# A two-layer sequence kernel: last gate by exponential and reciprocal, attention shares turned whole, two folded chunks

**Trace summary.** One profiled execution on the slowest core, in us unless ns is written; L12 is line 12 of the kernel. 1 busy time (PEld: TensorE's weight loads), 2 busy tenths in 40 slices (PEclk: granted clock), 3 DMA queues, 4 the chain that ended last, 5 costly groups with the idle time before them and its releaser, 6 DMA issues.

```text
span 218.3 us, 4289 instructions
## 1 busy us (share of the span) xinstructions
PE 205.2 (94%) x1653; PEld 101.5 (46%) x1658; DVE 188.3 (86%) x319; ACT 180.8 (83%) x310; POOL 0.2 (0%) x4
## 2 busy tenths in 40 slices
PE   8999999999999999999987997899999999999981
PEld 8464444444445444334422474456655584543320
DVE  2599999999799999999889999987887789789662
ACT  2647299949899999999879797589789998999984
POOL 0000000000000000000000000000000000000000
PEclk9999999999999999999999999999999999999999
DMA  7950203303001603010431210002101020212353
GB/s 161 312 208 1 86 14 97 97 2 98 2 0 46 196 0 96 1 51 1 146 96 48 53 51 32 19 4 99 42 9 51 3 79 24 96 53 96 113 195 125
DMA packets 17260, 15.86 MB, mean 73 GB/s; under 512 B 3380, under 2 KB 13256, under 8 KB 17240
## 3 DMA queue, kind: packets, MB, share of 16 engines
q1 hardware_dynamic: 16424, 15.38, 22.6%
q10 hardware_dynamic: 816, 0.21, 0.4%
HBM read 13.41 MB, written 2.17 MB: 71 GB/s over the span
## 4 chain that ended last, share of the span: by engine, by line
PE 57%; DVE 20%; ACT 19%; DMA 2%; issue 1%; SPq 0%; DVEq 0%
PE psum L310 57%; ACT silu_z L668 3%; ACT silu_z L666 3%; ACT silu_z L655 3%; DVE c_gate L899 2%; ACT L578 2%; DVE c_gate L904 2%; DMA silu_z<-norm_rows_kept 2%; DVE xconv L887 1%; DVE decay L891 1%; ACT L576 1%; DVE state L846 1%; DVE xconv L873 1%; ACT state L714 1%; DVE state L930 1%
## 5 line engine op out<-in xcount | busy, mean ns | idle before, releaser
L310 PE MATMUL psum<-xconv,comb 128*128 128x512 f32 x64 | 28.9, 599 | 0.0
L310 PE MATMUL psum<-xT,w_in 128*128 128x512 f32 (+1 forms) x56 | 25.0, 582 | 0.0
L823 DVE SCALAR_TENSOR_TENSOR state<-xp,vec,state 128x512 f32<-128x512 f32 x30 | 20.3, 746 | 2.7 <-ACT state L605 2.7
L310 PE MATMUL psum<-silu_z,mean_w 128*32 128x128 f32 (+1 forms) x190 | 20.3, 322 | 2.4 <-ACT silu_z L655 2.2
L310 PE MATMUL psum<-xT,decay 128*128 128x512 f32 x48 | 21.4, 597 | 0.0
L846 DVE TENSOR_TENSOR_SCAN state<-decay,state 128x1040 f32<-128x1040 f32 x8 | 18.6, 2325 | 0.8
L310 PEld LDWEIGHTS psum<-xconv,comb 128*128 128x128 f32 x64 | 11.8, 190 | 14.2 <-issue 14.2
L310 PE MATMUL psum<-state,w 128*128 128x512 f32 x32 | 17.4, 666 | 0.7 <-DVE state L869 0.7
L310 PE MATMUL psum<-c_gate,w 128*128 128x512 f32 x32 | 17.0, 624 | 0.2
L310 PE MATMUL psum<-xconv,w 128*128 128x512 f32 x32 | 16.6, 612 | 0.4 <-DVE xconv L953 0.4
L666 ACT ACTIVATE silu_z<-psum,eps 128x128 f32<-128x128 f32 (+1 forms) x32 | 15.1, 473 | 1.4 <-PE psum L310 1.1
(11 more groups left out here) (121 smaller groups left out, 394.6 us busy)
## 6 DMA issues: line engine op xcount, KB each, us to landing
silu_z<-norm_rows_kept SPq DMA_DIRECT2D x21, 256.0 KB, 3.2
b_gate<-gate_rows_kept SPq DMA_DIRECT2D x8, 256.0 KB, 3.3
c_gate<-gate_rows_kept SPq DMA_DIRECT2D x8, 256.0 KB, 3.8
out_t<-c_gate SPq DMA_DIRECT2D x8, 256.0 KB, 2.0
xT<-x_t SPq DMA_DIRECT2D x1, 1536.0 KB, 9.3
w<-weights SPq DMA_DIRECT2D x1, 576.0 KB, 8.8
w<-weights SPq DMA_DIRECT2D x1, 512.0 KB, 4.5
norm_rows_kept<-silu_z SPq DMA_DIRECT2D x21, 2.0 KB
```

The source lines that it names most:

```text
L310: return nc.tensor.matmul(out, lhs_t, rhs, start=first, stop=last, skip_group_check=open_group)
L823: stt(out=part, in0=xp[:, at % 2, h, :, tap:tap + SPAN], scalar=vec[:, col:col + 1], in1=part, op0=ALU.mult, op1=ALU.add).then_inc(after, 1)
```

**Starting point.**

| | before |
|---|---|
| median of 3 runs | 219.85 us (219.84 to 220.32) |
| the profiled execution, its time | 220.08 us |
| the profiled execution, its span | 218.3 us |
| granted TensorE clock | 1.00 throughout |
| ScalarE table loads | 30, of 1283 ns each |

**Task.**

```python
# block 1: gated linear recurrence
xc = conv1d_causal_4_taps(x_proj) + conv_b          # per channel, 256 channels
x_conv = silu(xc)
...
y = (h * C_gate + D * x_conv) * silu(z)             # h: scan of alpha and gated x_conv
x = layernorm(x + y @ W_out.T)
# block 2: x = layernorm(x + fp8-rounded(x) @ w_dq.T + bias)
# block 3: attention over the 8 sequences at each position
d2 = q2[:, None, :] + k2[None, :, :] - 2.0 * qk
sim = softmax(-0.5 * maximum(d2, 0), axis=1)
x = layernorm(x + einsum('tjb,jbe->tbe', sim, v))
# block 4: channel mixing with the previous token
r = sigmoid(xr @ W_r)
k_act = square(relu(xk @ W_k))
x = layernorm(x + r * (k_act @ W_v))
```

**Modification.** The last gate is computed as 1 / (1 + exp(-x)): ScalarE takes the exponential, and VectorE a new step `invert` with an addition and a reciprocal; the factor 0.5 on the weights of the values goes. The attention shares of a chunk are turned by one product with the identity, and ScalarE copies the result in four pieces into the diagonal blocks of one of two buffers that were cleared at the start; the bank kept for turning joins the others. Chunk 4 is no longer folded, so two folded chunks are left. `SPREAD`, the number of chunks of each norm whose variance goes by strips and a broadcast DMA, becomes (5, 6, 6, 6). The order of every engine and of the banks is new. The scores of a chunk are read in another order of columns, with as many products. Left out of the diff below are the other order lists, the column order and some waits at the start.

```diff
-FOLDED = (2, 3, 4,)
+FOLDED = (2, 3,)
-SPREAD = (4, 6, 6, 5)
+SPREAD = (5, 6, 6, 6)
...
+        prob_t = sb("prob_t", [P, 2, CHUNK])
...
-        q = prob_t = r = tiles(state, 0)
+        q = r = tiles(state, 0)
...
-        TURN_BANK = 7
-        RING = 7
+        RING = 8
...
             def turn(c):
-
                 pe.wait_ge(prob_done, c + 1)
-                if c == 0:
-                    pe.wait_ge(filled, 2)
-                else:
-                    pe.wait_ge(turned_done, c)
-                for g in range(GROUPS):
-                    for s in range(STRIPS):
-                        cols = slice(g * P + s * STRIP, g * P + (s + 1) * STRIP)
-                        last = mm(bank[TURN_BANK][strip(s), cols], prob[c][strip(s), strip(g)], ident[strip(s), strip(s)],
-                                  True, True, True)
-                last.then_inc(turned_ready, 1)
+                mm(take(("turn", c), turned_done, c + 1)[:, 0:P], prob[c], ident).then_inc(turned_ready, 1)
...
-                    last = mm(out[:, cols], v[c][:, cols], prob_t[c][:, cols])
+                    last = mm(out[:, cols], v[c][:, cols], prob_t[:, c % 2, cols])
...
             def keep_turned(c):
+
+                if c == 0:
+                    act.wait_ge(cleared, 1)
+                if c > 1:
+                    act.wait_ge(att_ready, c - 1)
                 act.wait_ge(turned_ready, c + 1)
-                nc.scalar.activation(prob_t[c], bank[TURN_BANK], ACT.Copy).then_inc(turned_done, 1)
+                for g in range(GROUPS):
+                    last = nc.scalar.activation(in_strips(prob_t[strip(g), c % 2, :])[:, :, strip(g)],
+                                                in_groups(psum_of("turn", c)[strip(g), 0:P]), ACT.Copy)
+                last.then_inc(turned_done, 1)
...
             def gate_sigmoid(c):
-                table("tanh")
+
+                table("log")
                 act.wait_ge(fr_ready, c + 1)
-                nc.scalar.activation(r[c], psum_of("fr", c), ACT.Tanh, scale=0.5).then_inc(r_done, 1)
...
+                nc.scalar.activation(r[c], psum_of("fr", c), ACT.Exp, scale=-1.0).then_inc(r_done, 1)
...
+            def clear(_):
+                nc.vector.memset(prob_t[:, :, :], 0.0).then_inc(cleared, 1)
+
...
-                fv = w[:, W_FV:W_FV + P]
-                ts(fv, fv, 0.5, None, ALU.mult)
...
+            def invert(c):
+                dve.wait_ge(r_done, c + 1)
+                ts(r[c], r[c], 1.0, None, ALU.add).then_inc(r_sum, 1)
+                dve.wait_ge(r_sum, c + 1)
+                nc.vector.reciprocal(r[c], r[c]).then_inc(r_inverse, 1)
+
             def gate_values(c):
-                dve.wait_ge(r_done, c + 1)
+                dve.wait_ge(r_inverse, c + 1)
                 dve.wait_ge(fv_ready, c + 1)
-                stt(out=y4[c], in0=r[c], scalar=1.0, in1=psum_of("fv", c), op0=ALU.add, op1=ALU.mult).then_inc(rv_done, 1)
+                tt(y4[c], psum_of("fv", c), r[c], ALU.mult).then_inc(rv_done, 1)
...
-                     (gate_values, (148, 152, 175, 178, 188, 192, 200, 203)),
-                     (sum4, (150, 157, 176, 179, 190, 193, 201, 204)),
-                     (norm4, (182, 191, 196, 202, 205, 206, 207, 208)))
...
+                     (invert, (157, 164, 168, 181, 192, 197, 206, 209)),
+                     (gate_values, (159, 174, 182, 191, 194, 199, 207, 210)),
+                     (sum4, (163, 177, 184, 193, 196, 201, 208, 211)),
+                     (norm4, (204, 212, 213, 214, 215, 216, 217, 218)))
```

More of the change, by code:

```diff
@@ L191, in build @@
             sem(n) for n in ("rows_ready", "rows_made", "diagonals_made", "folds_ready", "folds_made", "conv_ready"))
+        cleared = sem("cleared")
         prep_mm, prep, made, late_made = sem("prep_mm"), sem("prep"), sem("made"), sem("late_made")
@@ L224, in build @@
             sem(n) for n in ("diff_done", "xk_done", "xr_done", "fk_ready", "relu_done", "kact_done"))
+        r_sum, r_inverse = sem("r_sum"), sem("r_inverse")
         fr_ready, r_done, fv_ready, rv_done, y4_done, cen_ready, out_done, stored = (
@@ L291, in store @@
                 sp.dma_start(out_t[:, bass.ts(c, CHUNK)], result[c]).then_inc(stored, 16)
[L293 to L302, removed]
+            pipeline((keep_rstd1, (16, 17, 20, 21, 24, None, None, None)),
+                     (spread_rstd1, (18, 19, 22, 23, 25, None, None, None)),
+                     (keep_rstd2, (26, 28, 30, 32, 34, 36, None, None)),
+                     (spread_rstd2, (27, 29, 31, 33, 35, 37, None, None)),
+                     (keep_rstd3, (38, 40, 42, 44, 46, 48, None, None)),
+                     (spread_rstd3, (39, 41, 43, 45, 47, 49, None, None)),
+                     (keep_rstd4, (50, 51, 54, 55, 59, 60, None, None)),
+                     (spread_rstd4, (52, 53, 56, 57, 61, 62, None, None)), (keep_gates, (0, 1, 4, 6, 7, 10, 12, 13)),
+                     (spread_gates, (2, 3, 5, 8, 9, 11, 14, 15)), (store, (58, 63, 64, 65, 66, 67, 68, 69)))
             sp.wait_ge(stored, 16 * CHUNKS)
@@ L310, in mm @@
                 return nc.tensor.matmul(out, lhs_t, rhs, start=first, stop=last, skip_group_check=open_group)
-            BANKS = ("012345601234560123601236013620136201452360145360145360145325601432604324562452156106351035064125"
-                 "0632406140653420653421065324063216420165430214630256342056432064320410160415064356453625")
+            BANKS = ("012345670213456703452167036721450367214503672143506735061473210647216432635026507215207154023617"
+                 "453067123045713604571603574063517046321574063214076215037461503762150372150371503710731041041046")
             takes = []
@@ L486, in scores @@
                 out = take(("score", c), logit_done, c + 1)
-                k_sq_strips = k_sq[c].rearrange("p (g s n) -> p s g n", g=GROUPS, s=STRIPS)
+                k_sq_strips = k_sq[c].rearrange("p (s g n) -> p s g n", g=GROUPS, s=STRIPS)
                 for s in range(STRIPS):
@@ L491, in scores @@
                     for s in range(STRIPS):
-                        cols = slice(g * P + s * STRIP, g * P + (s + 1) * STRIP)
+                        cols = slice(s * P + g * STRIP, s * P + (g + 1) * STRIP)
                         mm(out[strip(s), strip(g)], q_sq[c][:, cols], half_w[:, :], False, False, True)
@@ L537, in centre4 @@
                 mm(take(("cen", c), out_done, c + 1), centre, y4[c]).then_inc(cen_ready, 1)
[L539 to L552, removed]
@@ new lines, in _ @@
+            pipeline((turn_rows, (1,)), (fold, (4,)), (convolve_x, (None, None, 12, 14, None, None, None, None)),
+                     (project, (0, 2, None, None, 5, 6, 7, 8)), (project_z, (16, 19, 25, 28, 30, 32, 36, 43)),
+                     (prepare, (3,)), (dt_product, (9, 13, 20, 21, 23, 26, 27, 34)),
+                     (gate_means, (10, 11, 15, 17, 18, 22, 24, 31)), (out_proj, (29, 35, 37, 39, 41, 44, 48, 81)),
+                     (var1, (33, 38, 40, 42, 45, 50, 51, 83)), (ffn, (46, 49, 53, 60, 66, 70, 75, 98)),
+                     (var2, (47, 52, 56, 63, 69, 76, 82, 105)), (queries, (54, 59, 65, 72, 79, 85, 92, 116)),
+                     (keys, (55, 58, 64, 73, 80, 88, 93, 117)), (values, (57, 62, 67, 74, 100, 102, 114, 127)),
+                     (scores, (61, 68, 71, 78, 89, 94, 99, 123)), (turn, (77, 84, 87, 97, 104, 106, 121, 133)),
+                     (attend, (86, 91, 95, 103, 109, 119, 126, 137)), (var3, (90, 96, 101, 110, 115, 125, 130, 142)),
+                     (mix_keys, (108, 112, 122, 129, 134, 141, 149, 154)),
+                     (mix_gate, (107, 111, 120, 128, 136, 144, 150, 157)),
+                     (mix_values, (113, 118, 132, 140, 143, 147, 156, 158)),
+                     (centre4, (124, 131, 138, 145, 151, 152, 159, 161)),
+                     (var4, (135, 139, 146, 148, 153, 155, 160, 162)))
@@ L586, in keep_x @@
                 here = xp[:, at % 2]
+                if c == CHUNKS - 1:
+                    act.wait_ge(folds_ready, 2)
                 if at > 1:
@@ L629, in steps @@
                 table("softplus")
+                if c == CHUNKS - 2:
+                    act.wait_ge(folds_ready, 2)
+                if c == CHUNKS - 1:
+                    act.wait_ge(conv_ready, 2 * len(FOLDED))
                 for h in range(HALVES):
@@ new lines, in gate_sigmoid @@
+                nc.scalar.activation(r[c], psum_of("fr", c), ACT.Exp, scale=-1.0).then_inc(r_done, 1)
+            pipeline((keep_x, (0, 1, None, None, 3, 5, 6, 10)), (keep_z, (20, 23, 35, 37, 40, 41, 45, 56)),
+                     (conv_silu, (2, 4, 11, 15, 17, 18, 19, 34)), (steps, (9, 13, 24, 27, 28, 31, 33, 42)),
+                     (sigmoid_gates, (7, 8, 16, 21, 22, 26, 38, 39)), (sigmoids, (12, 14, 25, 29, 30, 32, 43, 53)),
+                     (square1, (36, 44, 47, 49, 51, 58, 63, 97)), (inv_std1, (46, 48, 50, 52, 57, 66, 67, 99)),
```

(55 more changed lines are left out.)

**Outcome.** The kernel now needs 9.4% more time.

The changed kernel takes 240.34 us (240.06 to 241.84), the kernel before on the same chip 219.88 us (219.84 to 220.32): a ratio of 1.094, 95% interval 1.091 to 1.097, so 20.5 us slower. The profiled execution took 240.06 us and its span is 238.3 us.

The account below looks back on a forecast made before the run. TensorE and VectorE were taken as nearly full from 20 to 100 us, all three engines fairly full late. VectorE's 202 us of work plus 13 idle gave a 215 us span, 216.5 us measured time, range 212.5 to 222.

Parts of the forecast that it names:

- the price of the reciprocal: In the last gate on VectorE: a reciprocal over 512 columns was taken as a plain pass with more latency, 0.69 us.
- the strongest way to a slower kernel: Last gate: reciprocal at 7.7 ns a column, 4.1 us for 512; VectorE work 229 us, time about 242 us; slower 0.28.
- VectorE's work: Whole span: 188.3 us before, plus six taps, eight additions and eight reciprocals, about 202 us, making VectorE the fullest engine.
- the rival: The dearer reciprocal in the last gate, 4.1 us for 512 columns, time about 242 us; slower was given 0.28.
- The gain of 3.4 us: Whole kernel: the forecast time of 216.5 us, below the kernel before; faster was given 0.64.
- VectorE's idle time: Some 7 us at the start and another 4 to 6 from the last chunk's norm, 13 us added to 202.
- TensorE's work: Whole span: 205.2 us before, less 5.2 for the unfolded chunk, about 3 for turning, 1.3 for two variances: 195.5.
- the turning: On TensorE: one matmul of 0.4 us replaces the 256 small matmuls' share plus gaps, about 3 us less in all.
- ScalarE's work: Whole span: 180.8 us before, less 10.3 for table loads, plus 2.9 direct chunk and 4.3 copies: about 176 us.
- The eight saved table loads: On ScalarE: eight loads of 1.28 us fewer in the new order, 10.3 us saved, four of them between the last gates.

**Why the prediction was wrong.**

The prediction was 216.5 us, faster by 1.5%; measured was 240.3 us, slower by 9.4%.

**The step that failed: the price of the reciprocal.** The sum took the reciprocal of 512 columns for a plain pass of 0.69 us. It takes 3.35 us, eight times, on an engine that then has 219.0 us of work in a span of 238.3. That is the main cause of the outcome: with a plain pass of the same size in its place (a minimum, so that the gate is not computed) and all else kept, the changed kernel took 220.0 us instead of 240.3, so 20.3 of the 20.5 us lost come from it. With the reciprocal over half of the columns and a plain pass over the other half, the stretch from the first gate to the end was halfway between (one execution of each in the trace: 48.6, 58.5 and 69.7 us for none, half and all). In the old kernel with the gate alone changed, the plain pass in the reciprocal's place took the time from 244.5 us (one execution) to 222.0 us.

**How the rows were misread.** The trace of before had reciprocals of one column (155 ns) and of four (178 ns). The prediction set the four columns beside one other instruction of that size (171 ns) and found a difference of only 7 ns. That comparison takes two kinds of instruction, one of them seen once, at sizes where the fixed part is nine tenths of the row. The growth within one kind, 23 ns for three columns or 7.7 ns a column, was named as the strongest way to a slower kernel, with 4.1 us and 242 us; the time came within 2 us of that.

That nearness is in part luck, as rows of one and four columns give no rate at all. The first two rows below are of one kind of plain operation in the kernel before, at one and at four columns; the third is the one-column reciprocal in the trace of the changed kernel:

```profile
L786 DVE TENSOR_SCALAR minus_bq<-vec 128x1 f32<-128x1 f32 x1 | 0.1, 146 | 0.0
L801 DVE TENSOR_SCALAR row_sum<-row_sum 128x4 f32<-128x4 f32 x1 | 0.2, 171 | 0.0
L795 DVE RECIPROCAL inv_scale<-sc 128x1 f32<-128x1 f32 x1 | 0.2, 165 | 0.0
```

The plain operation grows by 25 ns, more than the reciprocal's 23, and yet takes 417 ns at 512 columns; at 25 ns for three columns it would take 4.4 us. The one-column reciprocal took 155 ns in one trace and 165 in the other, which makes the growth 23 or 13 ns. The prediction saw that small rows of every kind grow alike. From that it follows that they say nothing of the rate, and not that the rate is the plain one. The 242 us also added 229 us of VectorE's work to 13 us of idle time, where the runs have 219.0 and 19.3.

The rate that the runs showed is 6.25 ns a column on a fixed part of 153 ns: it gives 178 ns at 4, 1753 at 256 and 3353 at 512. A plain pass over two tensors grows by 1.04 ns a column (292 ns at 128, 692 at 512), so a reciprocal column costs six of them.

The Trainium skill, page "VectorE: DVE Perf Modes", section "First, the fixed hardware budget", says that the reciprocal runs as an iterative divide with a repeat count of 8. The traces agree in so far as a column costs more than one of a plain pass, by a factor of 6.0; how the engine computes it, no run shows.

**Where the prediction let the rival in too cheaply.** With two prices that its rows could not tell apart, 0.7 and 4.1 us, the outcome had two peaks, near 217 and 242 us. A range of 212.5 to 222 covered one of them, with 0.28 left for slower.

**The gain of 3.4 us was not there either.** With the reciprocal at the assumed price the changed kernel only ties with before (1.000, 0.997 to 1.004). The sum was VectorE's work plus its idle time, 202 + 13 = 215 us of span. With the plain pass it was 198.2 + 19.3 = 217.5. The second step that failed is therefore the idle time. The terms, against that run:

- VectorE's idle time was forecast as 7 us at the start and 4 to 6 at the end. It was 5.6 us in the first 20 us and 4.1 in the last 17.5. Left out was the middle: from 140 to 180 us VectorE was idle for 7.0 us (7.7 in the kernel before), in waits that results of TensorE and ScalarE and one broadcast transfer ended. In the changed kernel the idle time was 19.3 us too (238.3 less 219.0).
- VectorE's work, forecast 202, was 198.2 us: fair. It was 117.6 us busy between 20 and 140 us, where it was 115.0 before. The taps of chunk 4 (36 instead of 30 tap passes, 24.4 instead of 20.3 us) went onto the engine that was already full, and TensorE, with 7.1 us less of folded products for 1.9 us of projections, waited more: from 96 to 116 us TensorE was 14.75 us busy, where it was 18.39 before. The first gate started at 168.9 us instead of 166.3. The prediction had seen both engines full in this part, yet compared whole-span sums only. From the first gate to the end of the span it then took 48.6 us, where the kernel before took 52.0: in these two executions the 3.4 us were gained at the end and 2.6 of them lost ahead of it. Which part of the change gains them was not isolated.
- TensorE's work, forecast 195.5, was 199.7 us. About 3 us less were put down to the turning; one product of 128 columns took 3.5 us over the eight chunks and the 256 small products 3.6, since 32 records of 194 ns each passed in 0.45 us. ScalarE paid 8.5 us for the four-piece copies against 4.7, so 3.8 more where 4.3 was forecast.
- ScalarE's work, forecast about 176, was 176.3 us, though the terms written down for it add up to 177.7 (180.8 less 10.3, plus 2.9 and 4.3). The eight saved table loads were counted rightly, but were not the limit. In the old order the exponential gate with the plain pass was 1.0% slower (222.0 against 219.5) although ScalarE lost 9.8 us of work. VectorE was then 19.2 of 20 us busy between 180 and 200 us.

How much the lower granted clock (0.91 between 96 and 116 us against 1.00) adds, and what the unfolded chunk, `SPREAD` and the turning are each worth, was not isolated. No run undid one of them alone.

Part of it went well: with the gate at the same plain price the whole of the change stood at 220.0 us and the gate alone at 222.0, so the rest, order included, is worth about 2 us. Which part of it gives the 2 us was not isolated.

**What to carry to other kernels.**

The price of an instruction at a new size comes from the growth within its own kind, from two sizes of the same operation, and the larger one must be so wide that its columns outweigh the fixed part: from one to four columns a plain operation and a reciprocal grew alike here (25 and 23 ns). Where only tiny sizes are in the trace and two rates fit them, the forecast has two peaks and the range must say so, or the operation is measured once before it is spread over wide tiles. A division of a wide tile is better kept off a full VectorE: the gate as exponential, logarithm and exponential on ScalarE cost 0.59 + 0.63 + 0.63 us a chunk in the loaded table set, against 3.35 + 0.42 us of VectorE, and was 15.9 us faster here (224.4 against 240.3 us, with the tanh gate of the kernel before at 219.5). Before work is moved from one engine to another, compare them in the stretch where it lies: a full receiver can turn the giver's gain into waiting. And where a span is forecast as an engine's work plus its idle time, the idle time is read from every stretch, not from the two ends alone.

**What the runs showed of the hardware.**

The reciprocal's cost is linear in the columns to the nanosecond: 178, 1753 and 3353 ns at 4, 256 and 512 columns, 6.25 ns each.

Sixteen blocks of 32 x 32 turned by 32 small matmul records are not dearer than one product of 128 columns with the identity: 3.6 against 3.5 us for eight chunks. What differs is the copy out of PSUM, four pieces of 264 ns instead of one of 587.

TensorE's granted clock fell where the engine had been waiting. In the changed kernel with the gate on ScalarE:

```profile
100.00:104.00 4.00, 2.66 (x6) 1.05 (x6) 3.96 (x8) 2.53 (x4) 0.00 (x0) 1.00 0.33 102
104.00:108.00 4.00, 1.51 (x11) 0.37 (x11) 4.00 (x7) 3.81 (x7) 0.00 (x0) 0.94 0.00 0
108.00:112.00 4.00, 2.49 (x12) 1.05 (x12) 3.97 (x9) 2.35 (x5) 0.00 (x0) 0.50 0.19 66
112.00:116.00 4.00, 4.00 (x10) 1.68 (x9) 1.96 (x3) 0.78 (x2) 0.00 (x0) 0.70 0.20 68
```

It was 1.5 of 4 us busy, then had the lower level (0.50, 1.2 GHz) for 4 us, and was full for the next 4 us, in which VectorE waited 2.0 us for a matrix product. The kernel before stayed at 1.00 through the same stretch with 3.95 to 4.00 of 4 us busy up to 112 us. An engine made to wait by a full neighbour can so become the slower one for a while.
